# VectorE makes a new w0_lo behind the second half of w2_lo, and layer 0 waits for the mix made behind it

## The diff under test

The second half of w2_lo is made ahead of a new w0_lo instead of behind it (in step 1 the order stays). TensorE has no wait of its own for w0_lo after the first two samples: it used to be covered by the wait for w2_lo, made behind w0_lo. It now waits, from sample 3 on, for the sample's mix, which VectorE makes behind w0_lo, ahead of the matmuls that read w0_lo.

```diff
@@ the VectorE loop over s
                     rest_of_wup(s - FIRST_ROUNDED - 1)
-                if s < LAST:
+                if s == 1:
+                    rest_of_w0(s + 1, (0, 1), first)
+                rest_of_w2(s, 1)
+                if 2 <= s < LAST:
+
                     rest_of_w0(s + 1, (1,) if in_two_turns(s + 1) else (0, 1), first)
-                rest_of_w2(s, 1)
                 if s == 1:
                     angles(1)
                     finish_l2(1)
@@ the TensorE function l0_back
             def l0_back(s):
 
-
                 for c in range(C // 2, C):
                     pe.matmul(ps_l0[:, :], x_lo[s % 2][:, c * N:(c + 1) * N], w0_hi[s % 2][:, c * D:(c + 1) * D],
                               start=False, stop=False)
+                if s >= 3:
+                    pe.wait_ge(mix_made, s + 1)
                 for c in range(C):
                     if s < 2 and c in (0, C // 2):
                         pe.wait_ge(w0_lo_made[s], 3 + c // (C // 2))
```

## The program it belongs to

```python
x = x + (x @ W0[subject].T + b0[subject])        # layer 0, 8 subjects
x = x + rotate_pairs(x, amplitudes ** dt, frequencies * dt)   # layer 1, tokens mixed in pairs
x = x + (x @ W2[category] + b2[category])        # layer 2, 64 categories
h = relu(x @ W1[language] + b1[language])        # layer 3, an adapter with a norm, 9 languages
x = x + layernorm(x + h @ Wup[language] + bup[language]) * gamma + beta
```

## Where the time went without the edit

| what | value |
|---|---|
| median time | 1138.57 us |
| the profiled execution's own time | 1139.61 us |
| its span in the profile | 1137.4 us |
| TensorE matmul busy | 1108.8 us (97%) |
| VectorE / ScalarE / GpSimd busy | 911.6 / 778.6 / 676.6 us (80 / 68 / 59%) |
| mean granted TensorE clock | 0.992 |
| chain of waits, share of TensorE | 91% |
| starts of a rotation around a step with a new w0_lo | 545.57, then 555.36 us |
| the next rotation, without one | 563.81 us |
| w0_lo halves made (L896) | 14 |

### One profiled run, no edit

One profiled execution on the slowest core, in us unless ns is written; L12 is line 12 of the kernel. 1 busy time (PEld: TensorE's weight loads), 2 busy tenths in 40 slices (PEclk: granted clock), 3 DMA queues, 4 the chain that ended last, 5 costly groups with the idle time before them and its releaser, 6 DMA issues.

```text
span 1137.4 us, 28423 instructions
## 1 busy us (share of the span) xinstructions
PE 1108.8 (97%) x6074; PEld 928.4 (82%) x6074; DVE 911.6 (80%) x1353; ACT 778.6 (68%) x1822; POOL 676.6 (59%) x817
## 2 busy tenths in 40 slices
PE   7899999999999999999999999999999999999996
PEld 5688888888788888888788788888888888787885
DVE  6589778778977877778978878878877778888876
ACT  4477677677666767667767667767767667676764
POOL 7655565657565565566566565566565566565563
PEclk9899999999999999999999999999999999999998
DMA  8899889898988989898889889888988989798982
GB/s 280 330 352 337 309 283 349 308 314 287 384 313 287 344 305 312 287 339 332 328 304 360 301 292 335 309 307 309 360 307 288 339 306 346 274 378 306 323 290 74
DMA packets 97995, 355.08 MB, mean 312 GB/s; under 512 B 11922, under 2 KB 12054, under 8 KB 80372
## 3 DMA queue, kind: packets, MB, share of 16 engines
q1 hardware_dynamic: 96484, 352.10, 86.8%
q10 hardware_dynamic: 1296, 0.80, 0.2%
HBM read 318.51 MB, written 34.34 MB: 310 GB/s over the span
## 4 chain that ended last, share of the span: by engine, by line
PE 91%; DVE 2%; issue 2%; DMA 1%; ACT 1%; POOL 1%; SPq 0%; DVEq 0%; ACTq 0%; POOLq 0%
PE ps_mix L1119 10%; PE ps_l L1146 10%; PE ps_l L1108 10%; PE ps_l L1136 10%; PE ps_l L1092 10%; PE ps_l L1140 10%; PE ps_hT L1166 9%; PE ps_l L1103 5%; PE ps_l L1096 5%; PE ps_x3T L1156 5%; PE ps_y L1189 2%; PE ps_y L1187 2%; PE ps_y L1186 2%; DVE w_lo L905 1%; DMA x_beta<-beta 1%
## 5 line engine op out<-in xcount | busy, mean ns | idle before, releaser
L646 ACT ACTIVATE w_hi<-w_in 128x1024 fp32r<-128x1024 f32 x256 | 270.7, 1058 | 213.7 <-POOL w_in L500 213.7
L905 DVE TENSOR_TENSOR w_lo<-w_in,w_hi 128x1024 fp32r<-128x1024 f32 x256 | 334.5, 1307 | 20.4 <-ACT w_hi L646 19.6
L513 POOL TENSOR_SCALAR var_eps<-square_sum 128x1 f32<-128x1 f32 x128 | 24.4, 190 | 419.9 <-DVE w_lo L905 295.7
L934 DVE TENSOR_TENSOR x<-ps_l,rows 128x512 f32<-128x512 f32 x126 | 87.0, 691 | 120.1 <-PE ps_l L1146 117.6
L692 ACT ACTIVATE x3T<-ps_x3T,minus_bup 128x128 f32<-128x128 f32 x512 | 145.5, 366 | 43.3 <-PE ps_x3T L1156 40.1
L532 POOL TENSOR_TENSOR x_beta<-x,rows 128x512 f32<-128x512 f32 x128 | 169.7, 1325 | 0.0
L507 POOL TENSOR_TENSOR x_lo<-x_in,x_hi 128x512 fp32r<-128x512 f32 x127 | 164.0, 1291 | 8.5 <-ACT x_hi L622 8.5
L500 POOL TENSOR_TENSOR w_in<-w_in,ident 128x512 f32<-128x512 f32 x128 | 165.9, 1296 | 0.0
L1119 PEld LDWEIGHTS ps_mix<-mix,x 128*128 128x128 f32 x1024 | 125.3, 192 | 32.4 <-issue 32.1
L1092 PE MATMUL ps_l<-w_hi,x_hi 128*128 128x512 f32 x512 | 149.6, 414 | 0.0
L1146 PE MATMUL ps_l<-w_lo,x2T_hi 128*128 128x512 f32 x512 | 138.9, 391 | 6.0 <-DVE w_lo L905 6.0
(11 more groups left out here) (158 smaller groups left out, 1844.2 us busy)
## 6 DMA issues: line engine op xcount, KB each, us to landing
w_in<-W SPq DMA_DIRECT2D x128, 1024.0 KB, 6.5
rows<-sample_rows SPq DMA_DIRECT2D x128, 768.0 KB, 7.1
x_in<-xT SPq DMA_DIRECT2D x128, 256.0 KB, 6.1
w_in<-W SPq DMA_DIRECT2D x128, 256.0 KB, 4.9
out<-yb SPq DMA_DIRECT2D x128, 256.0 KB, 6.6
w_in<-W0T SPq DMA_DIRECT2D x7, 1024.0 KB, 5.5
wup_sb<-Wup SPq DMA_DIRECT2D x1, 2560.0 KB, 13.8
w_in<-W0T SPq DMA_DIRECT2D x4, 512.0 KB, 6.5
```

The costliest lines, as they stand in the source:

```text
L646: act.activation(w2_hi[:, halves[n]], w2_in[s % WB][:, halves[n]], ACT.Copy).then_inc(w2_hi_made, 1)
L905: dve.tensor_tensor(w2_lo[:, half], w2_in[s % WB][:, half], w2_hi[:, half].bitcast(fp32), ALU.subtract).then_inc(w2_lo_made, 1)
```

## Forecast, written ahead of the run

The prediction took TensorE, busy for 97% of the span, as the bound. Seven steps saving 0.35 us each made 2.4 us, with fold help and overlap harm put at nothing, giving 1136.2 us, range 1133.3 to 1138.7.

## On the chip

New time over old: 0.9974, so close to no change.

The changed kernel took 1135.01 us (median of 14 runs, 1134.04 to 1138.06), the kernel before 1138.12 us beside it (14 runs, 1136.99 to 1140.54). The ratio is 0.9974, with a 95% interval from 0.9966 to 0.9983: 3.1 us less, 1.9 to 3.9 us by the interval.

The account below looks back on a forecast made before the run.

Parts of the forecast that it names:

- the 0.2% at which I drew the line between "faster" and "the same": Whole kernel: chance 0.50 of faster by over 0.2%, 0.43 of within 0.2%, 0.07 of slower.
- The wait for w2_lo goes, and is worth 0.85 us a step to TensorE: Seven steps with a new w0_lo: w2_lo about 1.13 us earlier, layer 0's w0_lo matmuls near 552.3 instead of 553.14.
- Only some 0.35 us of it is kept, 2.4 us in all: The same seven steps: x1, which the rotation needs, comes only about 0.35 us sooner; seven times that is 2.4 us.
- Only x1, last in VectorE's chain behind layer 2's bias and the norm, holds TensorE back: VectorE's chain to x1 starts no sooner; its last link ends near 554.0, x1 began at 554.34 after 0.28 us idle.
- Help for the adjacent steps from GpSimd's earlier fold, and harm from its overlap with the end of w0_lo, cancel: Two adjacent steps: earlier w2 fold may help by some tenths of a us; overlap may slow it about as much.
- The collision: GpSimd's earlier w2 fold overlaps the end of w0_lo and may slow it by about as much as the fold helps.
- The new wait is free in ordinary steps: Ordinary steps: the mix ends at 568.04, matmuls behind the wait start at 570.03, so the wait is long fulfilled.

## Afterwards

### Why the prediction was right, and which step of it missed

**The main cause.** Seven steps make a new w0_lo. Two of them follow one another and five stand alone; in the two and in the first three of the five, half of w0_lo is made a step ahead. The kernel got 3.1 us faster (1138.12 to 1135.01 us, ratio 0.9974, 0.9966 to 0.9983) because in these seven steps TensorE no longer waits for the second half of w2_lo behind it. That wait was 6.0 us in seven times and is absent after the change (TensorE's smaller waits for x3, layer 2's output, and for the mix come in its place, 1.1 and 1.2 us), and the seven steps are 2.79 us shorter (70.28 to 67.49 us, rotation to rotation), out of 2.98 us between rotations 10 and 127. Only the order does this: with the new wait for the mix put in alone, VectorE's order left as it was, the kernel took 1138.06 us (ratio 1.0001, 0.9992 to 1.0010) and the 6.0 us stayed. The measured 0.26% is past the 0.2% at which I drew the line between "faster" and "the same", but its interval, 0.17 to 0.34%, lies across that line. Of the 1.2 us between my 1136.2 us and the measured time, 0.45 us is the kernel before, whose median fell from 1138.57 to 1138.12 us with more runs; the rest is the saving, 3.1 instead of 2.4 us.

**The wait for w2_lo goes, and is worth 0.85 us a step to TensorE.** Right: in the step between the rotations of samples 60 and 61, layer 0's last four matmuls start 0.94 us sooner after VectorE's x2T_lo (the operand that it makes just ahead of the swapped pair) than before, 3.26 instead of 4.20 us.

**Only some 0.35 us of it is kept, 2.4 us in all.** Right in kind, slightly low: 0.36 to 0.43 us a step, 2.79 us in the seven; x1 starts 0.36 us sooner (5.04 instead of 5.40 us behind x2T_lo). That VectorE's chain behind the mix starts no earlier is seen directly: x2T_lo to mix takes 2.87 us (551.41 - 548.54) and took 2.86 us (551.80 - 548.94).

**Only x1, last in VectorE's chain behind layer 2's bias and the norm, holds TensorE back.** This step missed in part. I took the last link of VectorE's chain for the only place where TensorE meets it. In the changed kernel TensorE meets it at the mix, at x3 and at x1, one close behind the other: of the 0.94 us, 0.42 us is lost ahead of the transposes, which wait for x3, and 0.13 us between them and the rotation, which waits for x1. With the norm ahead of x1 cut to 32 of 512 columns in the seven steps, x1 came about 0.5 us sooner, but the transposes still waited for x3, and the kernel took 1136.08 us (ratio 0.9983, 0.9974 to 0.9992), no less than the changed kernel. Of the five that stand alone, the three with half of w0_lo made ahead got only 0.1 us shorter (9.42 to 9.33) and gave that back in the step behind; in the other two 0.16 and 0.19 us was kept. With the norm's centring, which VectorE makes ahead of x3, cut short in these five steps instead, the wait for x3 went: the last two dropped from 9.5 to 9.1 us and gave 0.1 us back behind, but in the three others GpSimd's h_lo, which the adapter's second matmul needs, held TensorE next and nothing was kept. In the kernel before, either cut won nothing (1138.46 and 1138.09 us, ratio 0.9997 each): there the wait for w2_lo came last, and VectorE's chain behind the mix had room. Moving TensorE's new wait 0.67 us later cost 0.2 us a step, so some 0.45 us of what TensorE wins at the start of these matmuls is waited away again behind them. That the estimate came out nearly right is in part luck: x3 and x1 hold TensorE to nearly the same time, and I had looked at x1 alone.

**Help for the adjacent steps from GpSimd's earlier fold, and harm from its overlap with the end of w0_lo, cancel.** I put this term at nothing. The two steps with a new w0_lo that follow one another show no extra help: they are shorter by 0.43 us each, as two of those that stand alone are by 0.37 and 0.43. The collision came, with the other engine paying. In the step that ends with the rotation of sample 61 w0_lo still takes 1.21 us. GpSimd's first small operation (L513), released by the earlier w2_lo while VectorE makes w0_lo, takes 1.10 instead of 0.19 us. It keeps most of GpSimd's head start from arriving: the fold of w2 (L500) starts 552.20 - 548.54 = 3.66 us behind x2T_lo, and started 3.89 us behind it (552.83 - 548.94), though L513 was released 1.13 us sooner.

```profile
552.83 1.30 POOL L500 TENSOR_TENSOR w_in<-w_in,ident 128x512 f32<-128x512 f32 x1
```

```profile
552.20 1.28 POOL L500 TENSOR_TENSOR w_in<-w_in,ident 128x512 f32<-128x512 f32 x1
```

The first is the kernel before, the second the changed kernel. The 0.23 us that is left of the head start counts all the same. Behind the fold ScalarE makes w2_hi and then x3T, and the next front of layer 0 stands behind the adapter's matmul that reads x3T. In the three steps that stand alone and have half of w0_lo made ahead, that front starts 7.65 us behind x2T_lo, before 8.02 us, and it stayed at 7.65 us when x1 was put ahead of the norm, when the norm was cut and when the centring was cut. So in these steps this chain is a second limit, level with VectorE's. By an estimate from these numbers, with the fold at its old 3.89 us the front could not have come before about 7.88 us (7.65 + 0.23), so that up to there 0.14 instead of 0.37 us would have been kept. No run cut this chain short.

**The new wait is free in ordinary steps.** Right, within the noise: the 110 other steps between rotations 10 and 127 take 929.15 us, before 929.34 us.

### What to carry to other kernels

When a producer's order is changed so that one consumer gets its data sooner, count the gain up to the next thing that the same producer makes for the same consumer, not up to the end of its chain: here 0.94 us at the first matmul was 0.4 us at the next rotation, since x3 and x1 came from a chain that had not moved. An idle gap ahead of the last link (0.28 us before x1) gave a first estimate of what is kept (0.36 us), but check each link in between that the consumer reads. Cutting one link short in the old and in the new order tells whether it ends last. Read the step behind as well: here 0.1 us won in a step was given back in the next, because another engine's chain (GpSimd's fold, then ScalarE) had not moved. And a semaphore wait that is fulfilled long before cost nothing that could be measured in 125 steps (ratio 1.0001, 0.9992 to 1.0010).

### What the runs showed of the hardware

VectorE and GpSimd got in each other's way, all or nothing. GpSimd's L513, one element in each partition, in the kernel before and in the changed kernel:

```profile
551.97 0.19 POOL L513 TENSOR_SCALAR var_eps<-square_sum 128x1 f32<-128x1 f32 x1 [4.04 <-DVE w_lo L905]
```

```profile
550.44 1.10 POOL L513 TENSOR_SCALAR var_eps<-square_sum 128x1 f32<-128x1 f32 x1 [2.91 <-DVE w_lo L905]
```

In the first it runs beside VectorE's mix, which has an operand in PSUM, and takes 0.19 us. In the second it is released 0.17 us after VectorE began w0_lo, whose two inputs are both in SBUF, and ends at 551.54, 0.06 us after w0_lo does (550.27 + 1.21 = 551.48); w0_lo is not longer than in the kernel before, where L513 came behind it (1.21 us). In the changed kernel L513 took 0.70 to 1.10 us in just the seven steps with a new w0_lo, each time ending 0.05 to 0.06 us behind a w0_lo subtraction, and 0.19 us in the 121 others; in the kernel before it took 0.19 us in all 128. So the smaller operation did not share, it waited for the rest of the larger one. That agrees with the Trainium skill, "SBUF — State Buffer", section "Who interferes with whom": a VectorE instruction with two SBUF inputs contends with a GpSimd instruction that reads SBUF, and one with at most one SBUF input, outside the 2-port perf modes, does not. GpSimd's busy time rose from 676.6 to 683.1 us without more work, and 5.9 us of the 6.5 are these seven: a rise of busy time can be waiting.
